# Masked low tiles for queries and keys, keys laid out by GpSimd, one transposition of all maxima

**Profiler page.** The page is one execution under the profiler, slowest core; times in us unless marked ns, Lnnn a source line. Parts: engine busy times, 40 slices in busy tenths (PEclk is TensorE's granted clock), DMA queues, the critical chain, the costliest instruction groups (busy, mean ns, idle before and its releaser), DMA issues.

```text
span 351.9 us, 5344 instructions; the slowest of 8 cores (344.6 to 351.9 us)
## 1 busy us (share of the span) xinstructions
PE 314.6 (89%) x1964; PEld 253.9 (72%) x1964; DVE 212.7 (60%) x638; ACT 189.1 (54%) x392; POOL 77.3 (22%) x106
## 2 busy tenths in 40 slices
PE   2969997987697999899999999999989999899992
PEld 2866976765465555688988997699885555689991
DVE  2245337568999773553714685978998734564332
ACT  0338443447619646582384754786766577283450
POOL 7435402104464005105000110053610000000000
PEclk9969999899989999999999999999999996999997
DMA  6980000000000000000000000000000000000001
GB/s 159 295 270 6 1 3 0 0 2 0 1 0 3 0 0 2 0 3 0 3 0 2 0 2 21 1 2 1 2 0 2 1 21 2 0 2 0 3 0 44
DMA packets 3474, 7.50 MB, mean 21 GB/s; under 512 B 444, under 2 KB 2552, under 8 KB 3192
## 3 DMA queue, kind: packets, MB, share of 16 engines
q1 hardware_dynamic: 3448, 7.17, 7.2%
HBM read 6.41 MB, written 0.75 MB: 20 GB/s over the span
## 4 chain that ended last, share of the span: by engine, by line
PE 64%; DVE 21%; ACT 8%; POOL 2%; issue 2%; DMA 1%; SPq 0%; DVEq 0%; ACTq 0%
PE PC L1005 7%; PE P L917 5%; PE P L901 5%; PE P L751 5%; DVE MX L1389 4%; PE P L878 4%; PE P L711 4%; PE P L682 4%; PE P L684 4%; PE P L683 4%; ACT ET L1147 3%; PE P L1005 3%; DVE KZ L1373 3%; PE P L761 2%; PE PC L682 2%
## 5 line engine op out<-in xcount | busy, mean ns | idle before, releaser
L1389 DVE TENSOR_REDUCE MX<-P 124x1 f32<-124x367 f32 x96 | 44.4, 530 | 4.5 <-PE P L878 4.1
L1147 ACT ACTIVATE ET<-P 124x372 f32<-124x372 f32 (+1 forms) x96 | 39.5, 506 | 9.6 <-PE P L917 8.7
L1178 ACT ACTIVATE G<-PC,C 128x372 f32<-128x372 f32 x48 | 27.1, 574 | 25.1 <-PE PC L684 24.8
L1005 PE MATMUL PC<-W,G 128*124 128x128 f32 x288 | 37.6, 273 | 0.2 <-ACT G L1178 0.2
L1005 PEld LDWEIGHTS PC<-W,G 128*124 128x124 f32 x288 | 35.7, 186 | 1.5 <-ACT G L1178 0.8
L917 PE MATMUL P<-Q,KZ 128*124 128x372 f32 (+1 forms) x96 | 33.4, 401 | 2.9 <-ACT ET L1147 2.4
L878 PE MATMUL P<-KZ,Q 128*124 128x372 f32 x96 | 34.4, 395 | 1.2 <-DVE MX L1389 0.4
L598 POOL TENSOR_TENSOR smA<-smA,EXPO 124x3 f32<-124x3 f32 (+1 forms) x12 | 12.2, 1014 | 84.9 <-DVE smA L1289 60.4
L917 PEld LDWEIGHTS P<-Q,KZ 128*124 128x124 f32 (+1 forms) x96 | 17.0, 185 | 16.4 <-ACT ET L1147 9.6
L1127 ACT ACTIVATE QKR<-P,C 128x372 fp32r<-128x372 f32 x32 | 18.5, 579 | 14.4 <-PE P L684 13.1
L1478 DVE SCALAR_TENSOR_TENSOR HC<-PC,CB,HC 124x128 f32<-124x128 f32 x72 | 20.7, 343 | 9.1 <-PE PC L1005 8.8
(11 more groups left out here) (212 smaller groups left out, 698.3 us busy)
## 6 DMA issues: line engine op xcount, KB each, us to landing
WS<-in_split_w SPq DMA_DIRECT2D x1, 1536.0 KB, 15.7
W<-in_weights SPq DMA_DIRECT2D x1, 1280.0 KB, 19.1
W<-in_weights SPq DMA_DIRECT2D x1, 896.0 KB, 10.8
XX<-in_x SPq DMA_DIRECT2D x8, 95.5 KB, 3.7
FW<-in_ffw SPq DMA_DIRECT2D x1, 514.5 KB, 11.6
WS<-in_split_w SPq DMA_DIRECT2D x1, 512.0 KB, 7.1
out<-HC SPq DMA_DIRECT2D x4, 124.0 KB
ROW<-in_rows SPq DMA_DIRECT2D x1, 356.0 KB, 5.0
```

What stands on the lines that cost most here:

```text
L1005: mm = pe.matmul(tm((e + 1) % 2, k.PC)[:, c, :], chunk(k.G1[:, (2 * e + j) % 4, :], c), w("w2", 2 * e + j), start=(j == 0), stop=(j == 1))
L1147: s.activation(l.ET[0:rows, h % ET_HEADS, k, :], l.P[0:rows, st_bank(i), 0:NT], ACT.Exp, scale=FACTOR).then_inc(l.exp1.sem, 1)
L1178: s.activation(k.G1[:, t % 4, :], k.PC[:, bank, 0:NT], ACT.Gelu, bias=col("b1", t))\
L1389: v.tensor_reduce(l.MX[:, u // CH, u % CH:u % CH + 1], l.P[0:TP, (1 + u) % 3, 0:L], AX.X, ALU.max)\
```

**Timings so far.**

- time, median of 3 runs: 352.24 us (352.21 to 354.11)
- profiled execution, its own time: 353.65 us
- span of the slowest core in it (cores: 344.6 to 351.9): 351.9 us
- granted TensorE clock, per core: 0.965 to 0.992 of full
- TensorE busy: 314.6 us, 89%
- VectorE busy: 212.7 us, 60%
- ScalarE busy: 189.1 us, 54%
- GpSimd busy: 77.3 us, 22%
- the chain of waits that ended last: PE 64%, DVE 21%, ACT 8%, POOL 2%

**Reference program.**

```python
def _L1_attn_ref(x, qkv_w, qkv_b, out_w, out_b):
    b, s, d = x.shape
    h, c = 8, d // 8
    factor = 1.0 / jnp.sqrt(c)
    qkv = (x @ qkv_w.T + qkv_b).reshape(b, s, h, 3, c)
    q, k, v = (qkv[..., 0, :], qkv[..., 1, :], qkv[..., 2, :])
    scores = jnp.einsum('bshc,bthc->bhst', q, k) * factor
    attn = jax.nn.softmax(scores, axis=-1)
    ctx = jnp.einsum('bhst,bthc->bshc', attn, v).reshape(b, s, d)
    return ctx @ out_w.T + out_b

h = tok(x)
h = h + attn0(layernorm(h)); h = h + ffn0(layernorm(h))
h = h + _L1_attn_ref(layernorm(h), ...)
h = h + experts(layernorm(h), ...)
```

**Modification.** Each projected query or key tile took two ScalarE passes (rounded and full), then for the queries two GpSimd operations and for the keys two half-height VectorE operations. Now ScalarE writes one tile, which holds the rounded value in the rows of the low block and zero elsewhere (scale and bias are masked per row), and VectorE subtracts it from the PSUM tile with the bias added. For the queries that is the end; for the keys GpSimd then multiplies by a 0/1 column per head, so each head's tile has zeros in the other head's rows, and the tile isn't cleared ahead.

The row of ones in the keys' free block is at row p in pair p of heads. One transposition per chunk of a tile with all 8 maxima (12 in all for 4 sequences, where there were 48) gives a tile that is added to each of the four query tiles. The masked scores wait for the query tile of their pair; the banks are used in another order.

The bias of the values is multiplied by the output weights once and added with the output bias; GpSimd adds this and the bias of the first attention's embeddings to the residual. Values, embeddings and the second matmul of the feed-forward are evicted by ScalarE. Some semaphores of the experts are merged. The order lists of all engines are new (left out here; in TensorE's, for one, the two last first-layer sequences a2 and a3 run closer together, b3 comes ahead of b2, and the first expert of c0 falls later).

```diff
@@ layout of the score banks, new semaphores and buffers @@
 
-    return (1 + i) % 3 if i < ST_FREE else 1 + i % 2
...
-            l.presets = sig("presets", 2)
-            l.dveB = sig("dveB", 8)
+            l.presets = sig("presets", 1)
+            l.dveB = sig("dveB", 7)
+            l.bias_in = sig("bias_in", 2)
-            l.qk_full = sig("qk_full", 8)
+            l.qk_low = sig("qk_low", 8)
-            l.q_out = sig("q_out", 8)
+            l.kc_out = sig("kc_out", 4)
+            l.q_out = sig("q_out", 4)
-            l.mT_mm = sig("mT_mm", 4)
+            l.mT_mm = sig("mT_mm", 1)
-            l.M = buf("M", [TP, CH, NH, 64])
+            l.M = buf("M", [TP, CH, D])
-                l.QKF = buf_b("QKF", [128, 4, NT], F32, only_qk)
-                l.QKR = buf_b("QKR", [128, 4, NT], F32R, only_qk)
+                l.QKL = buf_b("QKL", [128, 4, NT], F32R, only_qk)
@@ gpsimd @@
 
+                yield "a.bias"
+                g.wait_ge(l.norm_ready.sem, l.norm_ready.at(n, 1))
+                gate(20 + b)
+                g.tensor_tensor(l.HA[:, :, :], l.HA[:, :, :], row3("be2"), ALU.add).then_inc(l.bias_in.sem, 1)
+
                 yield "a.rstd2"
                 power(pair(l.smA, 10), pair(l.smA, 1), 0, l.dveA, l.dveA.at(n, RSTD2_IN), l.powA)
 
...
 
                     yield "b.presets"
-                    g.memset(l.KZ[:, :, :].bitcast(F32), 0.0).then_inc(l.presets.sem, 1)
-
-                    yield "b.presets/1"
                     g.memset(l.V[:, :, :, HD + 1:32], 0.0)
                     g.memset(l.V[:, :, :, HD:HD + 1], 1.0)
-                    g.memset(l.M[:, :, :, :], 0.0).then_inc(l.presets.sem, 1)
+                    g.memset(l.M[:, :, :], 0.0).then_inc(l.presets.sem, 1)
                 yield "b.rstd1"
                 power(l.smB[:, 0, :], l.smB[:, 1, :], 0, l.dveB, l.dveB.at(n, RSTD3_IN), l.powB)
+
+                yield "b.bias"
+                if b == 0:
+                    g.wait_ge(out_bias.sem, 1)
+                g.wait_ge(l.n3_ready.sem, l.n3_ready.at(n, 1))
+                gate(16 + b)
+                g.tensor_tensor(l.HN[:, :, :], l.HN[:, :, :], OB[:, :].unsqueeze(1).to_broadcast([TP, CH, D]),
+                                ALU.add).then_inc(l.bias_in.sem, 1)
                 for p in range(4):
 
-                    yield f"b.qk{p}"
-                    at = 2 * (p % 2)
-                    g.wait_ge(l.qk_full.sem, l.qk_full.at(n, 2 * p + 1))
-                    gate(2 * p)
-                    g.tensor_scalar(l.QKR[:, at, :], l.QKR[:, at, :], col("qneg"), 0.0, ALU.mult,
-                                    ALU.add).then_inc(l.q_out.sem, 1)
-                    g.wait_ge(l.q_out.sem, l.q_out.at(n, 2 * p + 1))
-                    g.tensor_tensor(l.Q[:, p, :], l.QKR[:, at, :], l.QKF[:, at, :], ALU.add).then_inc(l.q_out.sem, 1)
+                    yield f"b.qk{p}/k"
+                    g.wait_ge(l.kc_out.sem, l.kc_out.at(n, p + 1))
+                    gate(4 * b + p)
+                    for i in range(2):
+                        last = g.tensor_scalar(l.KZ[:, 2 * p + i, :], l.QKL[:, (2 * p + 1) % 4, :], col("head", i), 0.0,
+                                               ALU.mult, ALU.add)
+                    last.then_inc(l.k_out.sem, 1)
@@ tensor @@
@@ -850,10 +864,11 @@
                         if i % 2 == 1:
                             yield f"b.qk{p}/k"
                         if i >= 3:
-                            pe.wait_ge(l.qk_full.sem, l.qk_full.at(n, i - 2))
+                            taken = l.q_out if i % 2 == 1 else l.kc_out
+                            pe.wait_ge(taken.sem, taken.at(n, (i - 3) // 2 + 1))
                         mm3(l.P[:, (1 + i) % 3, 0:NT], ws("qk", i), (l.XHb[:, :], l.XLb[:, :])).then_inc(l.qk_mm.sem, 1)
                 yield "b.values"
-                pe.wait_ge(l.qk_full.sem, l.qk_full.at(n, 6))
+                pe.wait_ge(l.kc_out.sem, l.kc_out.at(n, 3))
                 for c in range(CH):
                     mm = pe.matmul(tm(0, l.P)[:, c, :], chunk(l.XFb, c), w("v"), start=True, stop=True)
                 mm.then_inc(l.v_mm.sem, 1)
@@ -866,27 +881,25 @@
                             yield f"b.s{s}/1"
                         h, c = divmod(u, CH)
                         if u == 0:
-                            pe.wait_ge(l.presets.sem, 2)
-                            pe.wait_ge(l.qk_full.sem, l.qk_full.through(n))
+                            pe.wait_ge(l.presets.sem, 1)
+                            pe.wait_ge(l.q_out.sem, l.q_out.through(n))
+                        if u == 1:
+                            pe.wait_ge(l.kc_out.sem, l.kc_out.through(n))
                         if u == 2:
                             pe.wait_ge(l.v_out.sem, l.v_out.through(n))
                         if u >= 3:
                             pe.wait_ge(l.s1_max.sem, l.s1_max.at(n, u - 2))
                         if c == 0 and h % 2 == 0:
-                            pe.wait_ge(l.q_out.sem, l.q_out.at(n, h + 2))
+                            pe.wait_ge(l.q_out.sem, l.q_out.at(n, h // 2 + 1))
                             pe.wait_ge(l.k_out.sem, l.k_out.at(n, h // 2 + 1))
                         pe.matmul(l.P[0:TP, (1 + u) % 3, 0:NT], chunk(l.Q[:, h // 2, :], c), l.KZ[:, h, :],
                                   start=True, stop=True).then_inc(l.s1_mm.sem, 1)
 
                 yield "b.maxT"
                 pe.wait_ge(l.s1_max.sem, l.s1_max.through(n))
-                for p in range(4):
-                    if p == 3:
-                        pe.wait_ge(l.q2_out.sem, l.q2_out.at(n, 1))
-                    for c in range(CH):
-                        mm = pe.transpose(chunk(l.P[:, (1 + p) % 3, :], c),
-                                          l.M[:, c, 2 * p:2 * p + 2, :].rearrange("p h d -> p (h d)"), identT)
-                    mm.then_inc(l.mT_mm.sem, 1)
+                for c in range(CH):
+                    mm = pe.transpose(chunk(l.P[:, 0, :], c), l.M[:, c, :], identT)
+                mm.then_inc(l.mT_mm.sem, 1)
 
                 def attend(q):
 
@@ -910,10 +923,12 @@
                         if k > 0:
                             yield f"b.st{h}/{k}"
                         i = CH * h + k
-                        if i == 0:
+                        if k == 0 and h % 2 == 0:
+                            pe.wait_ge(l.q2_out.sem, l.q2_out.at(n, h // 2 + 1))
+                        if before_in_bank(i) is not None:
+                            pe.wait_ge(l.exp1.sem, l.exp1.at(n, before_in_bank(i) + 1))
+                        elif st_bank(i) == 0:
                             pe.wait_ge(l.q2_out.sem, l.q2_out.through(n))
-                        if i >= 3:
-                            pe.wait_ge(l.exp1.sem, l.exp1.at(n, before_in_bank(i) + 1))
                         pe.matmul(l.P[0:keys(k), st_bank(i), 0:NT], chunk(l.KZ[:, h, :], k, keys(k)), l.Q2[:, h // 2, :],
                                   start=True, stop=True).then_inc(l.st_mm.sem, 1)
                     if h == AV_AFTER:
...
+            def pe_s(b):
+                yield "s.ob"
+                pe.wait_ge(rest_loaded.sem, 16)
+                pe.wait_ge(small_loaded.sem, 48)
+                pe.matmul(PC[0:TP, 1, 0:D], col("vb").to_broadcast([128, TP]), w("out"), start=True,
+                          stop=True).then_inc(out_bias_mm.sem, 1)
+
             def pe_c(b):
                 (l, n), (k, m) = ab_of(b), c_of(b)
@@ scalar @@
@@ -1050,6 +1072,10 @@
                     s.activation(l.KQH[:, i, :], l.P[:, 2 * i, 0:NT], ACT.Identity,
                                  bias=col("bk2", i)).then_inc(l.kq_hi.sem, 1)
 
+                yield "a.emb"
+                s.wait_ge(l.embkq_mm.sem, l.embkq_mm.through(n))
+                s.activation(l.EMB[:, :, :], tm(1, l.P), ACT.Copy).then_inc(l.emb_out.sem, 1)
+
                 yield "a.exp"
                 s.wait_ge(l.max0.sem, l.max0.through(n))
                 for c in range(CH):
@@ -1077,6 +1103,11 @@
                     s.activation(l.G0[:, j, :], l.P[:, (1 + j) % 3, 0:NT], ACT.Gelu,
                                  bias=FW[:, 2 * H0 + j:2 * H0 + j + 1]).then_inc(l.gelu0.sem, 1)
 
+                yield "a.fc2"
+                s.wait_ge(l.ffn_mm.sem, l.ffn_mm.at(n, 6))
+                s.activation(l.Y0[:, :], l.P[:, 2, 0:NT], ACT.Identity,
+                             bias=FW[:, 2 * H0 + 4:2 * H0 + 5]).then_inc(l.y0_out.sem, 1)
+
                 yield "a.gelu"
                 s.wait_ge(l.next_in.sem, l.next_in.through(n))
                 s.activation(l.NG[:, :, :], l.NX[:, :, :], ACT.Gelu).then_inc(l.gelu_n.sem, 1)
@@ -1114,19 +1145,22 @@
                 s.wait_ge(l.n3T_mm.sem, l.n3T_mm.at(n, 1))
                 s.activation(l.XHb[:, :], l.P[:, 0, 0:NT], ACT.Copy).then_inc(l.xb_out.sem, 1)
                 s.activation(l.XFb[:, :], l.P[:, 0, 0:NT], ACT.Copy).then_inc(l.xb_out.sem, 1)
-                for p in range(4):
-
-                    yield f"b.qk{p}"
-                    if p >= 2:
```

(116 more changed lines are left out.)

229 lines of the change are left out of this document (110 added, 119 removed).

**Estimate beforehand.** The prediction took TensorE to bound most of the kernel, and VectorE the two attention stages' scores and maxima. It summed 4.5 + 2 + 1 - 1 = 6.5 us less, giving 345.7 us, range 340 to 350.5 us.

**Outcome.** Change in run time: -2.8%.

| | before | after |
|---|---|---|
| time, median (each of 4 runs on the same chip) | 352.44 us | 342.06 us (340.45 to 343.76) |
| ratio | | 0.9724, 95% interval 0.9681 to 0.9768 |
| span of the slowest core in the profiled execution | 351.9 us | 338.6 us |
| granted TensorE clock, median of each die | 0.978, 0.982 | 0.986, 0.985 |
| busy: TensorE, VectorE, ScalarE, GpSimd | 314.6, 212.7, 189.1, 77.3 us | 303.2, 201.0, 180.4, 70.3 us |

The change takes 10.4 us away, 2.8%. The forecast was 345.7 us with a range of 340 to 350.5. Executions in a slower state, in which the cores of a die show a lower clock, are left out of every time and ratio.

A forecast was written before the change was run, and what follows sets the result against it.

The forecast's parts named there:

- The dropped ScalarE pass: Projected tiles: ScalarE drops one of two 0.580 us passes for each of 32 tiles, 18.6 us; counted as nothing.
- VectorE's relief: Value evictions and output-bias additions leave VectorE, 4.4 us: 2 us counted in first attention stage, 1 us for second and first-layer evictions.
- The equal key passes: VectorE's 32 half-height key passes at 0.647 us become 32 full-height subtractions, taken as equal in time.
- The transpositions: TensorE, between last maximum and first masked score: 36 of 48 transpositions removed, 5.0 us busy, 4.5 us counted as gain.
- One microsecond given back for later keys and misfitting orders: 1 us taken off the gain, for the keys' later last step on GpSimd and orders not fitting real durations.
- GpSimd's load: GpSimd sheds 16 additions at 1.003 us, takes 32 multiplications and 8 bias additions; load stays about the same.
- The strongest counter-case: Late GpSimd key tiles cost some 2 us per batch before first scores, TensorE waits in mixed stages: 354 us.

**Why the prediction was right in its direction and range, and too small.**

**The main cause.** The change is 10.4 us faster (342.06 against 352.44 us, ratio 0.9724), and the gain has two parts. By the last sum of the 8-head attention 6.7 us are won (300.0 to 293.3 us, medians of the cores), because queries, keys and values reach their scores with less work on ScalarE and VectorE, and by the traces also on GpSimd, in orders woven for that. The last experts then take 43.8 instead of 47.0 us, 3.2 us less, by a new order of the same arithmetic; given to the kernel before alone, that order took 2.0 us off (ratio 0.9942, 0.9910 to 0.9973).

For the first part, single items were put back into the changed kernel. With the second ScalarE pass of each projected tile it took 350.35 us, 8.3 us more. With the evictions and bias additions on VectorE it took 350.09 us, 8.0 us more. With the transposition of the maxima done four times it lost about 3 us. These add up to more than the whole gain, since the new orders lean on each item: the new operations in the orders of before took 363.49 us, the old operations in the new orders 377.11 us, both slower than the kernel before. So they are prices within the new orders, not shares of the gain.

**The dropped ScalarE pass, nothing in the sum.** The forecast said of ScalarE "it doesn't bound the time, so I count nothing for it", without a reason; over the span it was busy 54%. In the new orders this is wrong by the 8.3 us above. There the second pair's projections took 20.7 us with two passes and 15.0 us with one. In the orders of before it is nearly right: the same stretch took 15.3 us with two passes. While the first batch was projected before the change, ScalarE was full, with 16 passes in 8.1 us and a gap of 0.36 us, but the chain to the first score ran over the queries' two GpSimd operations and VectorE's key passes. The time from the end of the first layers to the first maximum fell from 11.4 to 8.0 us, 3.4 us. Of these, 0.7 us are ScalarE's last pass ending sooner; the rest lies between that pass and the first maximum (3.4 us before, 0.6 us after).

**VectorE's relief, 3 us in the sum.** The place was right, the term mis-sized for the new orders. 9.3 us of VectorE work put back cost 8.0 us, in the first layers too (3.3 us by the end of the first pair's), where the forecast had left next to nothing. Some of it seems to be misfit: before the change the same work stood on VectorE and the first layers ended just as early (80.8 against 80.3 us).

**The equal key passes.** The forecast took the full-height subtractions as equal to the half-height key passes of 647 ns. They took 600 ns, and did so beside GpSimd's work as well; of the key passes before, those beside GpSimd's work took 765 ns. That they were taken as equal left out 1.5 us of VectorE's busy time (19.2 against 20.7 us).

**The transpositions, 4.5 us in the sum.** Right in kind. 36 matmuls were 3.8 to 4.7 us of TensorE's busy time, and putting them back cost some 3 us by the ratios and 4.5 us by the profiles. The times are too few and too far apart to call 4.5 us too much.

**One microsecond given back for later keys and misfitting orders.** This step had the wrong sign, and it is the clearest reason why the sum was too small. The orders were a gain: those of the last experts alone are the 2.0 us above, and that stage fell from 47.0 to 44.8 us, after the full change to 43.8. The keys' third engine left the first maximum no later, as it came 3.4 us sooner after the first layers. GpSimd's load was taken as the same, from its additions alone. It fell from 77.3 to 70.3 us, as the 10.3 us of scalings of the queries and the 5.1 us of clearing the key tiles went too. The strongest counter-case, late keys from GpSimd and waits of TensorE in the new orders at 354 us, didn't come about. The new operations in the old orders are slower still (363.49 us), but there TensorE waited for VectorE's subtractions, 8.4 us in the first attention stage.

**Luck in the number.** The forecast's 6.5 us is close to the 6.7 us won by the last sum of the attention, but it was made of other parts: nothing for ScalarE or for the queries' operations taken off GpSimd, and a loss for the orders. That the measured time lies within the range owes something to that.

**The clock.** The cores' granted clock rose from medians of 0.978 and 0.982 to 0.986 and 0.985. The medians of the cores differ in two stretches: between 80 and 120 us (0.96 before, 1.00 after), where TensorE is idle for 5.5 us instead of 6.65, and between 290 and 300 us (0.83 before, 1.00 after); after the change three of the eight cores have such a dip between 280 and 290 us instead. By the spans, 2% of 347 us before and 1.5% of 337 us after are some 2 us of the 10.4 us. That is an estimate, for a TensorE that is never idle. It seems a consequence of the shorter waits, but no run shows that.

**What stays open.** The queries' two GpSimd operations and the half-height key passes were not put back, though the chain before the first scores ran over them, so their part in the first 6.7 us is argued from the traces and not shown by a run. How much of the 8 us for each item would be left with orders woven anew for it was not tried, so these 6.7 us can't be shared out among the items. Nor was the placement of the biases tried apart from that of the evictions.

**What to carry to other kernels.**

An engine that is half idle over the span can be the bound of one stage, or become it once its neighbours are relieved. Before a saving on it is set to zero, look at its timeline in the stretch from which the next stage starts, count the passes per tile there, and follow the chain of waits: a full engine is not yet the one that the next stage waits for. When an operation moves to another engine, the release of its buffer moves too, and a hand-woven order that was good before can cost more than the operation saves. So put back single parts within the new order to find what it leans on, and don't read such prices as shares of the gain. And give a new order of unchanged work a term of its own in the sum, as the last experts show.

**What the runs showed of the hardware.**

- Some VectorE operations and GpSimd's slow each other when both work in SBUF. Three VectorE scalings of 124x128, which take 0.86 us undisturbed, took 2.08 us beside a GpSimd fill of 1.38 us; the key passes with two SBUF inputs took 867 ns on average with the old operations in the new orders, where GpSimd worked beside three quarters of them, and 647 ns before the change. With no GpSimd operation beside them they took 597 and 600 ns in these two kernels. The new subtraction, which reads one input from PSUM, took 596 ns alone and 600 ns beside GpSimd's work, over all eight cores. GpSimd's additions took 1,086 ns with the old operations in the new orders and 1,003 ns before the change. The Trainium skill, "GPSIMD Engine Reference", section "1. Specifications", names the shared SBUF interfaces, with contention for VectorE instructions that have two SBUF inputs; the traces agree, by 765 ns beside GpSimd's work against 597 ns without it before the change.
- On GpSimd the key copy, with one tile as input, took 580 ns for 128x372 elements, the queries' addition, with two, 1,003 ns. The keys' two masked copies cost it 1.16 us per tile; the queries' two operations had cost 1.65 us.
- A ScalarE pass with a column of scales beside the column of biases took 662 ns, with the biases alone 580 ns.
- TensorE's granted clock between 80 and 120 us was 1.00 after the change, with 5.5 us of idle time in the stretch, 0.96 before with 6.65 us, and 0.80 with the new operations in old orders, with 12.6 us (each on the slowest core); a mean of 0.80 is a mix of its two levels, 1.2 and 2.4 GHz.
